# Attention queries: the fifth product on 64 rows, parts of two outputs side by side, and a later turn of the probabilities

### What does this kernel compute?

```python
q_c = rmsnorm(hidden_states @ w_qa, g_qa)                 # rank 192
q = (q_c @ w_qb).reshape(b, s, NH, QK).transpose(0, 2, 1, 3)
q_nope, q_rope = (q[..., :ND], q[..., ND:])
...
q_rope = q_rope * cos + rotate_half(q_rope) * sin
...
scores = jnp.einsum('bhqd,bhkd->bhqk', query, key_s) * scaling
attn = jax.nn.softmax(scores, axis=-1)
out = jnp.einsum('bhqk,bhkd->bhqd', attn, v)
out = out.transpose(0, 2, 1, 3).reshape(b, s, NH * VD)
return out @ w_o
```

### What does the change do?

An output's first four products stay on 128 rows. The fifth, the low part of the 64-row query rows, is now made with the 64 high rows of `w1` alone: rows 0 to 63 for a rope output and rows 64 to 127 for a nope output, for which the preparation now writes the low rows of the nope columns into partitions 0 to 63. The product of the two low parts, which the old fifth product held too, is no longer made. The order within a group is: four products of a nope output, four of a rope output, then the two fifth products one after the other, and so for both outputs. Both banks of a group are signalled at its end. On VectorE the turn of the probabilities is cut off `normalise` and stands behind the last `rope` call of the unit.

```diff
--- before.py
+++ after.py
@@ -403,7 +403,7 @@
                 fv = fold_ps[:, :, :, :].rearrange("p a h r -> p a (h r)")
                 cols = bass.ds(FOLD + g * 256, 256)
                 lo(w["w0_lo"][:, cols], fv[:, 0, :], w["w0_hi"][:, cols])
-                lo(w["w1"][64:128, cols], fv[64:128, 1, :], w["w1"][64:128, cols]).then_inc(nope_done, 1)
+                lo(w["w1"][0:64, cols], fv[0:64, 1, :], w["w1"][0:64, cols]).then_inc(nope_done, 1)
 
             def out_low(m):
                 dve.wait_ge(out_hi, m + 1)
@@ -1032,38 +1032,40 @@
 
         @block.tensor
         def _(pe):
-            def queries(c, hf, first, banks=range(8)):
+            def queries(c, hf, first, groups=range(4)):
 
                 u = 2 * c + hf
-                if hf == 0 and banks[0] == 0:
+                if hf == 0 and groups[0] == 0:
                     pe.wait_ge(q_hi_done, 2 * c + 2)
                     pe.wait_ge(q_lo_done, 2 * c + 2)
-                for k in banks:
-                    g = k // 2
-                    if k < 4:
-                        if first and hf == 1 and k % 2 == 0:
-                            pe.wait_ge(rope_scaled, 3 + g)
-                        elif first and hf == 1:
-                            pe.wait_ge(nope_copied, 3 + g)
-                        elif k == 0 and not first:
-                            pe.wait_ge(c_lo_done, 2 * (u - 1))
-                    elif k % 2 == 0:
-                        pe.wait_ge(rope_scaled, 4 * u + g - 1)
-                    else:
-                        pe.wait_ge(nope_copied, 4 * u + g - 1)
-                    for m in range(2):
-                        if k % 2 == 0:
-                            col = (4 * hf + g) * 256 + m * P
-                        else:
-                            col = 2048 + (8 * hf + 2 * g + m) * P
-                        out = bank[:, k % 4, m, :]
+                for g in groups:
+                    if g == 0 and not first:
+                        pe.wait_ge(c_lo_done, 2 * (u - 1))
+                    rope_col = [(4 * hf + g) * 256 + m * P for m in range(2)]
+                    nope_col = [2048 + (8 * hf + 2 * g + m) * P for m in range(2)]
+                    rope_bank, nope_bank = bank[:, 2 * (g % 2), :, :], bank[:, 2 * (g % 2) + 1, :, :]
+
+                    def whole(out, col):
                         cols = slice(col, col + P)
                         pe.matmul(out, w["w0_hi"][:, cols], q_split[:, 0, :], start=True, stop=False)
                         pe.matmul(out, w["w0_lo"][:, cols], q_split[:, 0, :], start=False, stop=False)
                         pe.matmul(out, w["w0_hi"][:, cols], q_split[:, 1, :], start=False, stop=False)
                         pe.matmul(out, w["w1"][:, cols], q_split[:, 2, :], start=False, stop=False)
-                        mm = pe.matmul(out, w["w1"][:, cols], q_split[:, 3, :], start=False, stop=True)
-                    mm.then_inc(q_bank, 1)
+
+                    def part(out, col, rows):
+                        return pe.matmul(out, w["w1"][rows, col:col + P], q_split[rows, 3, :], start=False, stop=True)
+
+                    if g >= 2 or (first and hf == 1):
+                        pe.wait_ge(nope_copied, 4 * u + g - 1)
+                    for m in range(2):
+                        whole(nope_bank[:, m, :], nope_col[m])
+                        if m == 0 and (g >= 2 or (first and hf == 1)):
+                            pe.wait_ge(rope_scaled, 4 * u + g - 1)
+                        whole(rope_bank[:, m, :], rope_col[m])
+                        rope_part = part(rope_bank[:, m, :], rope_col[m], slice(0, 64))
+                        nope_part = part(nope_bank[:, m, :], nope_col[m], slice(64, P))
+                    rope_part.then_inc(q_bank, 1)
+                    nope_part.then_inc(q_bank, 1)
 
             def scores(c, hf, first):
 
@@ -1123,16 +1125,16 @@
             def first_queries():
                 pe.wait_ge(prepared["rope"][0], 4)
                 pe.wait_ge(prepared["nope"][0], 4)
-                queries(0, 0, True, range(2))
+                queries(0, 0, True, range(1))
 
             prepare_pe(pe, first_queries)
-            queries(0, 0, True, range(2, 8))
-            queries(0, 1, True, range(4))
+            queries(0, 0, True, range(1, 4))
+            queries(0, 1, True, range(2))
             pe.wait_ge(*prepared["turned"])
             scores(0, 0, True)
             pe.wait_ge(*prepared["rope"])
             pe.wait_ge(*prepared["nope"])
-            queries(0, 1, True, range(4, 8))
+            queries(0, 1, True, range(2, 4))
             pe.wait_ge(*prepared["out"])
             weigh(0, 0, False)
             scores(0, 1, False)
@@ -1426,10 +1428,13 @@
                 dve.wait_ge(den_done, u + 1)
                 nc.vector.reciprocal(rden[:, :], den[:, :]).then_inc(rden_done, 1)
 
-            def normalise(c, hf, first):
+            def normalise(c, hf):
                 u = 2 * c + hf
                 dve.wait_ge(rden_done, u + 1)
                 nc.vector.tensor_tensor(sv, sv, with_bcast(rden[:, :], S), ALU.mult).then_inc(normed, 1)
+
+            def turn_probs(c, hf, first):
+                u = 2 * c + hf
                 dve.wait_ge(normed, u + 1)
                 if not first:
                     dve.wait_ge(c_bank, u)
@@ -1494,8 +1499,9 @@
                 rope(c, 0, (0,), False)
                 sums(c - 1, 1)
                 rope(c, 0, (1,), False)
-                normalise(c - 1, 1, False)
+                normalise(c - 1, 1)
                 rope(c, 0, (2, 3), False)
+                turn_probs(c - 1, 1, False)
                 if last:
                     dequantise(0)
                     dequantise(1)
@@ -1507,9 +1513,10 @@
                 rope(c, 1, (0,), False)
                 sums(c, 0)
                 rope(c, 1, (1,), False)
-                normalise(c, 0, False)
+                normalise(c, 0)
+                rope(c, 1, (2, 3), False)
+                turn_probs(c, 0, False)
                 residual(c - 1, 0, first)
-                rope(c, 1, (2, 3), False)
                 if not last:
                     split_q(c + 1)
                 if last:
@@ -1525,7 +1532,8 @@
             shift(0, 0)
             rope(0, 1, (2, 3), False)
             sums(0, 0)
-            normalise(0, 0, True)
+            normalise(0, 0)
+            turn_probs(0, 0, True)
             split_q(1)
             weighed_lo(0, 0)
             shift(0, 1)
@@ -1537,7 +1545,8 @@
                 chunk(c, False)
             chunk(NC - 1, False, True)
             sums(NC - 1, 1)
-            normalise(NC - 1, 1, False)
+            normalise(NC - 1, 1)
+            turn_probs(NC - 1, 1, False)
             weighed_lo(NC - 1, 1)
             adapter_low(0)
             adapter_low(1)
```

### What did one profiled run look like?

How to read it: one execution, slowest core, us unless ns; L and a number is a source line. 1 busy time by engine, 2 the same in 40 slices (tenths; PEclk the granted TensorE clock), 3 DMA queues, 4 the chain that set the end, 5 groups by cost and what they waited for, 6 DMA issues and landing times.

```text
span 1078.8 us, 23694 instructions
## 1 busy us (share of the span) xinstructions
PE 1044.1 (97%) x7808; PEld 870.3 (81%) x7808; DVE 701.2 (65%) x1122; ACT 416.9 (39%) x745; POOL 241.4 (22%) x382
## 2 busy tenths in 40 slices
PE   5999979989999999999999999999999999999998
PEld 5888867868888888888888888888888877777876
DVE  3666666776676756767675677767666775545554
ACT  4666643323333333333332332333333334334442
POOL 3333221131122211112221111122211224022220
PEclk9999989999999999999999999999999999999999
DMA  7778443132232323233232323323232344366664
GB/s 297 245 244 279 159 104 97 50 91 59 81 88 53 99 74 96 55 90 88 51 96 69 100 58 93 88 51 90 65 110 51 91 111 144 118 181 175 178 191 132
DMA packets 79437, 123.84 MB, mean 115 GB/s; under 512 B 23835, under 2 KB 38946, under 8 KB 77222
## 3 DMA queue, kind: packets, MB, share of 16 engines
q1 hardware_dynamic: 62038, 94.63, 29.4%
q10 hardware_dynamic: 17360, 28.72, 9.7%
HBM read 64.57 MB, written 25.17 MB: 83 GB/s over the span
## 4 chain that ended last, share of the span: by engine, by line
PE 66%; DVE 8%; SPq 7%; DMA 5%; issue 5%; POOL 4%; ACTq 2%; ACT 1%; DVEq 0%; POOLq 0%
PE o_ps L1112 8%; PE o_ps L1113 7%; PE o_ps L1116 7%; SPq L939 6%; PE s_ps L1081 5%; POOL rot L1341 4%; DMA heads<-rot 3%; PE bank L1065 3%; PE bank L1064 3%; PE bank L1063 3%; PE bank L1062 3%; PE bank L1061 3%; PE s_ps L590 3%; PE s_ps L592 2%; DVE rot_b L1400 2%
## 5 line engine op out<-in xcount | busy, mean ns | idle before, releaser
L1341 POOL TENSOR_TENSOR rot<-rot_a,rot_b 128x512 f32<-128x512 f32 x96 | 151.6, 1580 | 581.7 <-DVE rot_b L1400 575.2
L1112 PE MATMUL o_ps<-n_hi,c_hi 128*128 128x512 f32 x512 | 204.0, 399 | 0.2 <-ACT c_hi L1279 0.2
L1113 PE MATMUL o_ps<-n_lo,c_hi 128*128 128x512 f32 x512 | 200.2, 391 | 0.0
L1444 DVE TENSOR_TENSOR c_lo<-bank,c_hi 128x1024 fp32r<-128x1024 f32 x64 | 78.4, 1225 | 153.4 <-ACT c_hi L1279 153.4
L1061 PE MATMUL bank<-q_split,w_hi 128*128 128x256 f32 x512 | 145.3, 284 | 2.4 <-DVE rot_b L1400 2.4
L1064 PE MATMUL bank<-q_split,w 128*128 128x256 f32 x512 | 144.9, 283 | 0.0
L1063 PE MATMUL bank<-q_split,w_hi 128*128 128x256 f32 x512 | 144.9, 283 | 0.0
L1062 PE MATMUL bank<-q_split,w_lo 128*128 128x256 f32 x512 | 144.9, 283 | 0.0
L1065 PE MATMUL bank<-q_split,w 128*128 128x256 f32 x512 | 144.9, 283 | 0.0
L1116 PE MATMUL o_ps<-n_hi,c_lo 128*128 128x512 f32 x512 | 131.3, 389 | 0.0
L1253 ACT ACTIVATE heads<-bank 64x512 f32<-64x512 f32 x128 | 75.8, 592 | 136.5 <-PE bank L1065 128.8
(11 more groups left out here) (158 smaller groups left out, 1792.1 us busy)
## 6 DMA issues: line engine op xcount, KB each, us to landing
heads<-rot SPq DMA_DIRECT2D x352, 64.0 KB, 2.0
heads<-rot ACTq DMA_DIRECT2D x160, 64.0 KB, 2.1
x_in<-in_x_cols SPq DMA_DIRECT2D x16, 512.0 KB, 7.7
up<-in_up_rows SPq DMA_DIRECT2D x8, 1024.0 KB, 4.9
wo<-in_wo_rows SPq DMA_DIRECT2D x8, 1024.0 KB, 7.7
x_res<-in_x SPq DMA_DIRECT2D x16, 512.0 KB, 4.0
s_x<-x_out SPq DMA_DIRECT2D x16, 512.0 KB, 3.0
out<-heads ACTq DMA_DIRECT2D x32, 256.0 KB, 3.5
```

The lines of the kernel that those rows point to most:

```text
L1112: pe.matmul(o_ps[:, tl, :], c_hi[:, j, toks], w["n_hi"][:, n, :], start=(n == 0), stop=False)
L1113: pe.matmul(o_ps[:, tl, :], c_hi[:, j, toks], w["n_lo"][:, n, :], start=False, stop=False)
L1341: nc.gpsimd.tensor_tensor(rot[:, :, g, :], rot_a[g % 2][:, :, :], rot_b[g % 2][:, :, :], ALU.add).then_inc(rope_added, 1)
L1444: nc.vector.tensor_tensor(view(c_lo), weighed[:, :, tl, :, :], view(c_hi).bitcast(F32), ALU.subtract).then_inc(c_lo_done, 1)
```

### How long did it take before?

| | before |
|---|---|
| median of 3 runs | 1081.68 us (1081.67 to 1084.42) |
| the profiled execution: time, span | 1080.85 us, 1078.8 us |
| TensorE busy, matmuls | 1044.1 us (97%), 7808 |
| VectorE busy | 701.2 us (65%) |
| ScalarE busy | 416.9 us (39%) |
| GpSimd busy | 241.4 us (22%) |
| granted clock of TensorE, mean | 0.997 |
| each of the five products of the queries | 512 matmuls, 283 ns as recorded |
| TensorE waiting for the transfers into `heads`, all units | 5.3 us in 9 waits |
| TensorE waiting for the turned probabilities | 7.6 us in 2 waits |

### Faster or slower?

Run time went up by 6.5%.

| | before | after |
|---|---|---|
| median | 1081.68 us (1080.93 to 1084.42, 4 runs) | 1152.38 us (1151.13 to 1153.58, 4 runs) |
| ratio to before, 95% interval | | 1.0647 (1.0627 to 1.0667) |
| span of the profiled execution | 1078.8 us | 1151.3 us |
| TensorE busy, matmuls | 1044.1 us, 7808 | 1115.4 us, 7808 |

A forecast was written before the change was run, and what follows sets the result against it. TensorE and the chain of rotation, add and transfers end together; the change lengthens the second. Units 0.9 us longer give 27 us, 1109 us; with the pair's price 1.2 us, 37 us, 1119 us. Predicted 1116 us, range 1094 to 1146.

The forecast's parts named there:

- the price of a pair: On TensorE, at 0.1 us for each entry and exit of the array's shape, a pair costs 0.2 us and saves 0.12.
- A branch with an exit of 0.2: On TensorE, if leaving the small shape costs twice the 0.1 us taken, the kernel takes 1140 us.
- the 1.2 by which a unit should grow: Per unit: first rotation some 0.9 us later, plus about 0.3 us as the pairs delay the first group's end; 37 us.
- the transfers' 1119: Kernel time if each unit grows by some 1.2 us because the scores wait for the last transfer: 37 us more.
- the case for a faster kernel: Parts overlap without gap, and transfers have hidden slack or earlier third and fourth rotations shorten them: 1051 us; faster, chance 0.12.
- The saving of one step: On TensorE, a pair's two parts side by side save 0.12 us for each of 256 pairs, 31 us in all.
- The second chain's delay: Rope bank, rotation, add, transfers, scores: signalled at its group's end, the first bank makes 30 units 0.9 us longer, 27 us.
- The main line of the prediction: The late first rope bank delays rotation, transfers and scores, so a unit becomes some 0.9 us longer: 27 us, 1109 us.
- its second thought: The pair on TensorE may cost more than it saves, ending the first group about 0.3 us later still: 1119 us.
- the turn frees nothing ahead of the second rotation: On VectorE, the moved turn stood behind the second rotation, so moving it frees none of the delayed chain; no gain.
- the earlier third and fourth rotations: On VectorE, they might shorten the transfers; part of the way to 1051 us, faster by over 0.3% at chance 0.12.

### Why was the prediction wrong?

The direction was forecast, slower with a chance of 0.84; the time, 1116 us in a range of 1094 to 1146, was too low for 1152.38.

**The main cause of the measured time is the change of the array's tiling, from 128 rows to 64 and back, around each pair of fifth products.** TensorE paid 1.46 us for a pair of outputs instead of 1.20: 0.09 us ahead of the pair (0.21 against a step of 0.12), 0.19 behind it (0.31), 0.10 more on the full product after that (0.22), and 0.12 saved, 256 times 0.26 = 66.6 us. With the same order and the fifth products on 128 rows there were no gaps and the kernel took 1115.03 us; on 96 rows there were none either and it took 1115.19; and with half as many changes of tiling for the same 512 small products 1117.33, where 49 us were expected back and 35 came, since the wait for the transfers grew by 12.

**The step that failed was the price of a pair: its exit was sized too small, and the price was put on the wrong path.** The prediction took 0.1 us for each entry and each exit, from a single entry in the trace before (0.22 us against 0.12). The entry was right (0.09). The exit costs 0.29: 0.19 until the first full product starts, and 0.10 more until the second. A pair so costs 0.38 and not 0.2. A branch with an exit of 0.2 gave 1140 us and was still short; its own terms don't lead to that figure, but to 1128 at most (0.18 us net for each of 256 pairs on TensorE).

The prediction let the pairs count only as far as they delay the first rope bank, 0.3 us of the 1.2 by which a unit should grow, because it took the transfers for what sets the time. It never summed TensorE over all eight pairs of a unit. By its own terms that is 0.08 us net x 256 = 20 us, 1102 us, and so below the transfers' 1119. With the measured price the order turns round. The first rope bank is late by 0.9 + 0.09 x 2 + 0.29 = 1.4 us (the trace has 1.5: the rotation starts 3.0 us into the unit, 547.33 - 544.31), which on the transfers' path would make about 1124 us by the same sum; TensorE's own path takes 0.26 us x 256 = 67 us more, which makes 1148. The measured 1152.38 is TensorE's path and a part of the lower clock.

A row to size the exit by was in the trace before: around the small products on 4 rows of the last chunk the timeline of TensorE reads

```profile
850.43 0.37 PE L1148 MATMUL s_ps<-scales_bias,pick 4*128 4x512 f16 x1
850.74 0.50 PE L1112 MATMUL o_ps<-n_hi,c_hi 128*128 128x512 f32 x1
851.07 0.39 PE L1113 MATMUL o_ps<-n_lo,c_hi 128*128 128x512 f32 x1
851.30 0.39 PE L1112 MATMUL o_ps<-n_hi,c_hi 128*128 128x512 f32 x1
```

where the steps are 0.31, 0.33 and then 0.23, the plain one: 0.08 and 0.10 too much, at a change of type as well. It would have given 0.18 for the exit, 0.09 + 0.18 - 0.12 = 0.15 for the pair and 38 us on TensorE. That is nearer and still too low. In the changed kernel the first gap behind the pair is 0.19 us and not 0.08; why it is larger there was not tested.

**The parts run side by side, as the case for a faster kernel wanted, and it was not enough.** With both on the same 64 rows the kernel took 1177.95 us and the pair 0.12 us more. The saving of one step was real, 31 us by the steps (26 us between the two medians, the rest open); the gaps around it cost 97 (0.38 x 256).

**The second chain's delay was forecast in kind, but it did not set the time.** The chain goes from the first rope bank over the rotation, the add and the transfers to the scores. The prediction said that signalling the first rope bank at the end of its group delays the first rotation by about 0.9 us and the scores with it, 27 us in all. With the fifth products back on 128 rows, so without the gaps but with 20 products in a group, the first rotation started 2.6 us into the unit against 1.5, TensorE waited 32.9 us for the transfers in 28 waits against 5.3 in 9, and the kernel took 1115 us, 33 above the kernel before. In the changed kernel TensorE is slower than that chain (88% of the chain that ended last is its own, and it waited 5.2 us for the transfers in 3 waits), so the delay is hidden behind it. The two costs don't add: about 1115 us by the transfers, 1152 by TensorE, and the larger one is seen.

**The forecast "slower" was right, in part for another reason than the one given.** The main line of the prediction reached it by the transfers, and by that cost alone the kernel would have been slower too (1115 us). The 1152 us that were measured come from the gaps, which were its second thought.

**The turn of the probabilities has a small gain of its own.** The prediction said rightly that the turn frees nothing ahead of the second rotation, and left open whether the earlier third and fourth rotations would help. With the turn moved alone, in the kernel before, the time was 1078.67 us, 0.2% less (ratio 0.9981, 0.997 to 0.9991), and the waits for the transfers fell from nine to three (5.3 to 4.1 us). The third and fourth rotations come earlier with it, and so do the last five transfers of a unit, which ScalarE issues; that these had been landing at the edge is an inference.

The Trainium skill, "TensorEngine Tiling (Array Packing)", under Key Properties, says that going from one tiling mode to another drains TensorE while going from tile to tile does not. This case agrees on both: 0.38 us a round trip from 128 rows to halves of 64, and two halves started together. The same page's table under Theoretical Speedup has up to 2x for a dimension of 64; that was had here within the pair, and lost around it.

### What carries over to other kernels?

A matmul on 64 rows among matmuls on 128 costs a round trip through another tiling: price it per change (0.38 us here, three plain steps), not per matmul, and gather enough small products behind one change that what they save exceeds it. Even four of them, in two pairs, saved only 0.24 us and lost. Before moving a signal to the end of a longer group, follow what it releases: here, with no gaps in TensorE, the first rotation came 1.1 us later and the kernel took 33 us more, though no engine did more work. And where two chains end together, the time follows the later of the two, so each has to be summed over the whole unit by itself; taking away the dearer cost only uncovered the other.

### What did the runs show of the hardware?

- Number of rows: matmuls on 96 rows among those on 128 had steps of 0.12 us all round; around a pair on 64 rows, side by side, the steps were 0.21, 0.31 and 0.22.
- The cost behind the small products reaches over two starts (0.31 and 0.22 us), as the weight loads show: the first full product's weights are loaded with its matmul and not 0.12 us ahead.
- The add on GpSimd takes 1.28 us beside one kind of VectorE work and 2.22 us beside another (both in the chain shown for the fifth products on 128 rows); the shorter one runs while VectorE sums the exponentials (a reduction), the longer one while it multiplies the probabilities and rotates the third bank. What they share was not tested.
